# One comparison per token tile in the expert slot list, and the token number moved into the one-hot rows

## The chip, the cores and the metric

The kernel runs on one core of a Trainium2 chip. The metric is the device time of one execution in microseconds; 1199.4 us is the median of three runs of the kernel before.

## The reference

Two transformer layers with adaptive layer norms, 2 sequences of 1024 tokens, width 256. The first layer's feed-forward picks 8 of 64 experts for each token. The change lies in the kernel's own way of computing this sum: it first writes down which token stands in which expert slot.

```
x = x + ga * attention0(layernorm(x) * (1 + ca) + sa)
h = layernorm(x) * (1 + cb) + sb
logits = h @ gate_w.T                      # 2048 tokens x 64 experts
topv, topi = jax.lax.top_k(logits, 8)
rw = softmax(topv)
W = zeros((N, 64)).at[arange(N)[:, None], topi].set(rw)
inter = silu(gate) * up                    # per expert
out = einsum('nei,ehi->nh', inter * W[:, :, None], dp_w)
# + shared expert; then the second layer (attention, retrieval experts, MLP)
```

## The kernel before

The 2048 tokens are 16 tiles of 128. Every (token, choice) pair gets a slot number; a slot is row `slot & 127` of slot tile `slot >> 7`, of which there are 192. The list of tokens by slot is made by TensorE: for each token tile and each of its 8 choices it multiplies a one-hot of the row (128 x 128, `op16`) with a one-hot of the slot tile that carries the token number (128 x 192, `oj16`), and adds all 128 products in one PSUM bank. VectorE makes the `oj16` planes, GpSimd the first three (`KP`) of the eight `op16` planes, and ScalarE the other five, as an absolute difference and then relu(1 - d). Three buffers rotate, and each engine waits for TensorE before it writes a buffer again. VectorE turns the finished list into indices, and GpSimd then starts the gathers of the expert stage (L1542), which need them.

Of the kernel before, what the change touches and what calls it, by code (L numbers as in the profile page):

```python
# [12 lines left out]
F16 = mybir.dt.float16  # L13
ALU = mybir.AluOpType
ACT = mybir.ActivationFunctionType
AX = mybir.AxisListType

P = 128
BATCH, SEQ, D = 2, 1024, 256
T = BATCH * SEQ  # L20
NT = T // P
# [6 lines left out]
E0, I0, TOPK = 64, 64, 8  # L28
SLOTS = (T * TOPK + E0 * (P - 1)) // P
UNITS0 = (SLOTS + 1) // 2  # L30
# [16 lines left out]
def bc(ap, axis, n):  # L47

    v = ap.unsqueeze(axis)
    shape = list(v.shape)  # L50
    shape[axis] = n
    return v.to_broadcast(shape)
# [13 lines left out]
def build(nc, a):  # L66
# [13 lines left out]
    def sb(stack, name, shape, dt=F32):  # L80
        return stack.enter_context(nc.sbuf_tensor(name, shape, dt))

    with ctx:
# [532 lines left out]
        with ExitStack() as st:  # L616
# [230 lines left out]
            slots = sb(st, "slot", [P, NT * TOPK], I32)  # L847
            part_i = sb(st, "slot_part", [P, NT * TOPK], I32)
            row_f = sb(st, "slot_row", [P, NT * TOPK])
            tile_f = sb(st, "slot_tile", [P, NT * TOPK])  # L850
            nrow_f = sb(st, "minus_row", [P, NT * TOPK])
            spread = sb(st, "spread", [P, 2 * UNITS0])
            w8 = sb(st, "weights8", [P, NT, TOPK])
            w_scr = sb(st, "weight_scratch", [P, 4, E0])
# [5 lines left out]
            iota16 = sb(st, "iota16", [P, 2 * UNITS0], F16)  # L860
            tokf = sb(st, "token_of", [P, NT])
# [12 lines left out]
            op16, oj16 = [], []  # L874
# [22 lines left out]
            s_cnt, s_q, s_end, s_past, s_eb, s_regs, s_rank, s_slot, s_op, s_oj, s_l, s_idx, s_gate, s_wt, s_dist, s_opa = \  # L897
# [9 lines left out]
            T_BANK = (0, 2, 4, 4)  # L907
            L_BANK = (6, 7, 6, 7)
            S_BANK0 = (2, 3, 6, 7)
            KP = 3  # L910

            def pt_count(t):

# [4 lines left out]
            with nc.Block() as block:  # L918
# [248 lines left out]
                def _(act):  # L1167
# [17 lines left out]
                    for t in range(NT + 1):  # L1185
                        if t < NT:
                            n = (t % TB + 1) * P
# [8 lines left out]
                        if v in hi_blocks:  # L1196
# [3 lines left out]
                            n = (v % TB + 1) * P  # L1200
# [22 lines left out]
                    def distances(t):  # L1223
                        if t >= 3:
                            act.wait_ge(s_l, t - 2)
                        for k in range(KP, TOPK):
                            n = t * TOPK + k
                            last = nc.scalar.activation(op16[t % 3][:, k, :], iota16[:, 0:P], ACT.Abs,
                                                        bias=nrow_f[:, n:n + 1])
                        last.then_inc(s_dist, 1)  # L1230

                    def hits(t):
                        act.wait_ge(s_dist, t + 1)
                        nc.scalar.activation(op16[t % 3][:, KP:, :], op16[t % 3][:, KP:, :], ACT.Relu, bias=1.0,
                                             scale=-1.0).then_inc(s_opa, 1)

                    def shared_out(t):
                        act.wait_ge(s_shd_p, t + 1)
# [11 lines left out]
                    for i in range(UNITS0 + 1):  # L1250
                        u = i
                        if u < UNITS0:
# [7 lines left out]
                            for n in range(2):  # L1260
                                last = nc.scalar.copy(gus[:, u % 2, n, :], big[:, bass.ds(values4[2 * (u % 2) + n], D)])  # L1261
# [18 lines left out]
                def _(dve):  # L1280
                    link = c_link(dve)
# [46 lines left out]
                    for t in range(NT + 1):  # L1328
                        if t < NT:
                            n = (t % TB + 1) * P  # L1330
# [8 lines left out]
                        if t >= 1:  # L1339
                            u = t - 1  # L1340
                            n = min(u % TB + 1, 4) * P
# [24 lines left out]
                    for n in range(BATCH):  # L1366
                        dve.wait_ge(s_rank, n + 1)
                        last = nc.vector.tensor_tensor(key[:, n * TB:(n + 1) * TB, :],
                                                       ps[:, n, :].rearrange("p (t e) -> p t e", t=TB),
                                                       m16[:, n * TB:(n + 1) * TB, :], ALU.mult)  # L1370
                    link(last)
                    for t in range(NT):
                        last = nc.vector.max(pos[:, t, :], key[:, t, :])
# [5 lines left out]
                    nc.vector.tensor_copy(row_f[:, :], part_i[:, :]).then_inc(s_slot, 1)  # L1379
                    dve.wait_ge(s_slot, 1)  # L1380
                    link(nc.vector.tensor_scalar(part_i[:, :], slots[:, :], 7, None, ALU.logical_shift_right))
                    link(nc.vector.tensor_copy(tile_f[:, :], part_i[:, :]))

                    def one_hot_tiles(t):
                        if t >= 3:
                            dve.wait_ge(s_l, t - 2)
                        for k in range(TOPK):
                            n = t * TOPK + k
                            last = nc.vector.tensor_scalar(oj16[t % 3][:, k, :], iota16[:, :], tile_f[:, n:n + 1],
                                                           tokf[:, t:t + 1], ALU.is_equal, ALU.mult)  # L1390
                        last.then_inc(s_oj, 1)

                    one_hot_tiles(0)
                    dve.wait_ge(s_end, 1)
# [106 lines left out]
                @block.gpsimd  # L1501
                def _(pool):
                    ints = lrep[:, :, :].rearrange("p t e -> p (t e)").bitcast(I32)
                    made = chain("c_pool", pool)
                    nc.gpsimd.iota(ints[:, 0:2 * UNITS0], pattern=[[1, 2 * UNITS0]], base=0, channel_multiplier=0)
                    made(nc.gpsimd.iota(ints[:, 2 * UNITS0:2 * UNITS0 + NT], pattern=[[P, NT]], base=1,
                                        channel_multiplier=1))
                    made(nc.gpsimd.memset(ones16[:, :], 1.0))
                    made(nc.gpsimd.memset(later16[:, :], float(P)))
                    nc.gpsimd.affine_select(tri16[:, :], ones16[:, :], pattern=[[1, P]], base=0, channel_multiplier=-1,  # L1510
                                            compare_op=ALU.is_ge, fill=0.0).then_inc(s_cst, 1)
                    nc.gpsimd.affine_select(later16[:, :], later16[:, :], pattern=[[1, E0]], base=-1,
                                            channel_multiplier=-1, compare_op=ALU.is_ge, fill=0.0).then_inc(s_cst, 1)
                    nc.gpsimd.tensor_copy(tokf[:, :], ints[:, 2 * UNITS0:2 * UNITS0 + NT])
                    made(nc.gpsimd.iota(ints[:, 512:512 + 2 * UNITS0], pattern=[[0, 2 * UNITS0 // NT], [P, NT]], base=1,
                                        channel_multiplier=1))
                    nc.gpsimd.tensor_copy(spread[:, :], ints[:, 512:512 + 2 * UNITS0])
                    nc.gpsimd.tensor_copy(iota16[:, :], ints[:, 0:2 * UNITS0]).then_inc(s_cst, 1)
                    pool.wait_ge(s_cst, 3)
                    ln_pool(pool, 1)  # L1520
                    for g in range(NG):
                        cols = slice(g * GW, (g + 1) * GW)
                        pool.wait_ge(s_shs, g + 1)
                        nc.gpsimd.tensor_tensor(sh_in[:, cols], sh_silu[:, cols], sh_up[:, cols],
                                                ALU.mult).then_inc(s_shp, 1)
                    pool.wait_ge(s_shp, NG)
                    pool.wait_ge(s_slot, 1)
                    for t in range(NT):
                        if t >= 3:
                            pool.wait_ge(s_l, t - 2)  # L1530
                        for k in range(KP):
                            n = t * TOPK + k
                            last = nc.gpsimd.tensor_scalar(op16[t % 3][:, k, :], iota16[:, 0:P], row_f[:, n:n + 1],
                                                           None, ALU.is_equal)
                        last.then_inc(s_op, 1)
                    pool.wait_ge(s_idx, 1)
                    pool.wait_ge(s_xst, 16 * NG)
                    for u in range(UNITS0):
                        if u >= 4:
                            pool.wait_ge(s_t, u - 3)  # L1540
                        for i in range(2):
                            nc.gpsimd.indirect_dma_start(  # L1542
                                xg[:, u % 4, i, :], None, row_dram,
                                bass.IndirectOffsetOnAxis(ap=idxg[:, 2 * u + i:2 * u + i + 1].bitcast(U32), axis=0))\
                                .then_inc(s_xg[u % 4], 16)
                    pool.wait_ge(s_gu, UNITS0)
                    for n in range(2):
                        pool.wait_ge(s_yst[n], 16 * (UNITS0 // 2))
                    for t in range(NT):
                        if t >= 2:  # L1550
                            pool.wait_ge(s_ac, t - 1)
                        for k in range(TOPK):
                            n = t * TOPK + k
                            nc.gpsimd.indirect_dma_start(  # L1554
                                yg[:, t % 2, k, :], None, y_dram,
                                bass.IndirectOffsetOnAxis(ap=slots[:, n:n + 1].bitcast(U32), axis=0))\
                                .then_inc(s_yg[t % 2], 16)
                        if t in (5, 9, 13):
                            ln_pool(pool, 2, ((t - 5) // 4,))
# [1265 lines left out]
```

## Time and profile before

| | before |
|---|---|
| device time, three runs | 1198.74, 1199.4, 1199.93 us |
| span of the profiled execution | 1256.3 us |
| TensorE busy | 933.2 us (74%) |
| VectorE busy | 861.6 us (69%) |
| ScalarE busy | 555.8 us (44%) |
| GpSimd busy | 519.0 us (41%) |
| first `oj16` instruction starts | 167.3 us |
| first gather of the expert stage starts | 204.9 us |

The span is that of one execution under the profiler and is longer than the timed ones; times inside it are read from its own start. Busy shares are averages over stages with different limits. In the rows, PE is TensorE, DVE is VectorE, ACT is ScalarE and POOL is GpSimd. `op16` and `oj16` lie in the tile that the profile calls `room`.

### The profile page before, as it was taken

Reading aid. Unit: us, or ns where it says so; the run is one execution under the profiler, and the core shown is the slowest. Engines: PE = TensorE matmul, PEld = TensorE weight load, DVE = VectorE, ACT = ScalarE, POOL = GpSimd, SP = SyncE. Lnnn points to the kernel's source line nnn. Section 1 sums busy time; section 2 is a strip of 40 time slices with the busy share of each in tenths; the row PEclk is TensorE's granted clock in tenths of the full one; section 3 lists DMA queues with packets and bytes.
Section 4 is the critical chain, followed back from the end, with each engine's and each line's share of the span. In section 5 each row is a group of like instructions: output and inputs, shape, how many; then the busy total and the mean of one; then the engine's idle time right before and its main releaser. Section 6 shows DMA issues by size and latency. Waiting matters only on the chain. (4 is left out here: it accounts for less than half of the span.)

```text
span 1256.3 us, 16890 instructions
## 1 busy us (share of the span) xinstructions
PE 933.2 (74%) x5172; PEld 596.7 (47%) x5172; DVE 861.6 (69%) x2535; ACT 555.8 (44%) x1243; POOL 519.0 (41%) x532
## 2 busy tenths in 40 slices
PE   7899865778787878400000898999998889999887
PEld 6666744556565656200000442333332357778565
DVE  6478794577776766346554498888889378967465
ACT  3322285445454445200000446777777563443553
POOL 3200078666666664667676443111121144353000
PEclk9999975898998899555555899999999999999899
DMA  4061333555555555633233451223311310110001
GB/s 153 19 248 34 77 94 80 160 175 166 178 176 173 170 172 172 188 88 97 82 100 88 133 172 58 69 72 84 86 40 27 109 38 26 38 51 14 1 17 51
DMA packets 74522, 124.97 MB, mean 99 GB/s; under 512 B 12282, under 2 KB 52288, under 8 KB 73024
## 3 DMA queue, kind: packets, MB, share of 16 engines
q1 hardware_dynamic: 58944, 81.80, 21.3%
q0 software_dynamic: 15360, 41.96, 12.0%
q8 instruction: 42, 0.69, 0.2%
q14 instruction: 48, 0.39, 0.1%
q10 hardware_dynamic: 128, 0.13, 0.1%
HBM read 83.80 MB, written 35.66 MB: 95 GB/s over the span
## 5 line engine op out<-in xcount | busy, mean ns | idle before, releaser
L1542 POOL DMA_INDIRECT h_t<-modulated_rows,ga_rows x192 | 181.6, 946 | 110.8 <-PE ps L1120 52.2
L2023 DVE CUSTOM_DVE_ANT_0 masked<-ps,causal 128x128 f32<-128x128 f32 (+7 forms) x256 | 181.1, 754 | 41.7 <-PE ps L1828 40.7
L1554 POOL DMA_INDIRECT big<-expert_rows,slot x128 | 125.5, 981 | 63.3 <-issue 39.0
L1132 PE MATMUL ps<-h_t,xn 128*128 128x128 f32 x768 | 113.4, 295 | 40.6 <-issue 40.4
L145 PE MATMUL ps<-consts,xn 128*128 128x128 f32 x128 | 21.4, 322 | 156.3 <-issue 107.0
L2003 ACT ACTIVATE xn<-ps 128x512 f32<-128x512 f32 (+3 forms) x256 | 111.7, 512 | 44.3 <-PE ps L1850 43.4
L1132 PEld LDWEIGHTS ps<-h_t,xn 128*128 128x128 f32 x768 | 102.0, 207 | 49.2 <-issue 49.0
L1461 DVE SCALAR_TENSOR_TENSOR xn<-big,weights,xn 128x256 f32<-128x256 f32 x128 | 62.3, 487 | 80.5 <-DMA big<-expert_rows,slot 64.8
L1264 ACT COPY h_t<-ps 128x512 f32<-128x512 f32 x96 | 56.0, 583 | 111.1 <-PE ps L1120 72.6
L151 ACT ACTIVATE h_t<-ps,modc 128x512 f32<-128x512 f32 x24 | 17.4, 777 | 174.2 <-DVE modc L1485 105.8
L145 PEld LDWEIGHTS ps<-consts,xn 128*128 128x128 f32 x128 | 17.9, 168 | 161.2 <-issue 112.9
L1438 DVE TENSOR_TENSOR rows_b<-rows_b,ps 64x128 f32<-64x128 f32 x192 | 55.8, 291 | 52.9 <-ACT rows_b L1270 43.5
L1447 DVE COPY h_t<-ps 128x512 f32<-128x512 f32 x96 | 66.4, 691 | 36.9 <-PE ps L1145 28.2
L1850 PE MATMUL ps<-qk 99*128 99x512 bf16 (+3 forms) x288 | 86.6, 333 | 5.4 <-ACT xn L2003 3.1
L1145 PE MATMUL ps<-xn,rows_b 64*128 64x256 f32 x384 | 72.2, 451 | 18.1 <-issue 17.8
L1828 PE MATMUL ps<-qk 96*128 96x512 bf16 (+3 forms) x288 | 74.6, 327 | 11.8 <-DVE hmax L2023 9.4
L1120 PE MATMUL ps<-consts,h_t 128*128 128x128 f32 x384 | 68.2, 305 | 8.4 <-DMA h_t<-modulated_rows,ga_rows 8.4
L119 POOL TENSOR_TENSOR rstd<-veps,minus_half 128x4 f32<-128x4 f32 x16 | 17.3, 1080 | 133.1 <-DVE veps L130 132.9
L1261 ACT COPY xn<-big 128x256 f32 x192 | 67.6, 401 | 7.8 <-issue 7.0
L1433 DVE COPY xn<-room 64x256 f32 x192 | 61.4, 320 | 8.4 <-DMA room<-in_down 7.1
L1796 POOL TENSOR_SCALAR_AFFINE_SELECT rzb<-rzb 128x512 f32<-128x512 f32 x24 | 15.2, 634 | 124.5 <-ACT rzb L2003 124.5
L1120 PEld LDWEIGHTS ps<-consts,h_t 128*128 128x128 f32 x384 | 44.1, 151 | 42.2 <-issue 42.2
(321 smaller groups left out, 2195.4 us busy)
## 6 DMA issues: line engine op xcount, KB each, us to landing
expert_rows<-h_t SPq DMA_DIRECT2D x96, 256.0 KB
qk<-qk_parts SPq DMA_DIRECT2D x72, 128.0 KB, 2.7
big<-in_gu SPq DMA_DIRECT2D x8, 1024.0 KB, 11.6
qk_parts<-parts SPq DMA_DIRECT2D x16, 384.0 KB, 2.6
raw<-in_mlp SPq DMA_DIRECT2D x16, 384.0 KB, 3.1
room<-in_down SPq DMA_DIRECT2D x4, 1024.0 KB, 10.9
h_t<-modulated_rows,ga_rows POOLq DMA_INDIRECT x192
h_t<-qk_parts SPq DMA_DIRECT2D x24, 128.0 KB, 2.7
```

Source lines behind the costliest of these rows:

```text
L1120: last = nc.tensor.transpose(ps[:, u % 2, (i * KC + c) * P:(i * KC + c + 1) * P], xg[:, u % 4, i, c * P:(c + 1) * P], ident)
L1132: last = nc.tensor.matmul(ps[:, 2 + u % 2, i * P:(i + 1) * P], gus[:, u % 2, i, c * P:(c + 1) * P], hs[:, u % 2, (i * KC + c) * P:(i * KC ...
L1145: last = nc.tensor.matmul(ps[:, 4 + 2 * (u % 2) + i, 0:D], its[i * H:(i + 1) * H, u % 2, :], downs[i * H:(i + 1) * H, u % 2, :], start=Tru ...
L1261: last = nc.scalar.copy(gus[:, u % 2, n, :], big[:, bass.ds(values4[2 * (u % 2) + n], D)])
L1447: nc.vector.tensor_copy(ys[:, u % 2, :, :], ps[:, 4 + 2 * (u % 2):6 + 2 * (u % 2), 0:D]).then_inc(s_ye, 1)
L1461: link(nc.vector.scalar_tensor_tensor(xn[:, t, :], yg[:, t % 2, k, :], w8[:, t, k:k + 1], xn[:, t, :], ALU.mult, ALU.add))
L1542: nc.gpsimd.indirect_dma_start(xg[:, u % 4, i, :], None, row_dram, bass.IndirectOffsetOnAxis(ap=idxg[:, 2 * u + i:2 * u + i + 1].bitcast(U ...
L1554: nc.gpsimd.indirect_dma_start(yg[:, t % 2, k, :], None, y_dram, bass.IndirectOffsetOnAxis(ap=slots[:, n:n + 1].bitcast(U32), axis=0))\
L1828: last = nc.tensor.matmul(out, qs[v % 3][0:KR, h, i * P:(i + 1) * P], ks[v % 3][0:KR, h, lo:lo + wd], start=True, stop=True)
L1850: last = nc.tensor.matmul(out, ks[v % 3][0:KM, h, j * P:(j + 1) * P], qs[v % 3][0:KM, h, q0 * P:q0 * P + wd], start=True, stop=True)
L2003: nc.scalar.activation(p_tile(at, h)[:, 0:w], ps[:, ST + s % 3, 0:w], ACT.Exp, scale=HD ** -0.5).then_inc(s_exp, 1)
L2023: nc.vector.tensor_tensor_reduce(masked[:, at % 2, 0:k], ps[:, bank:bank + (k + GW - 1) // GW, :] .rearrange("p a n -> p (a n)")[:, 0:k], ...
```

## The change

VectorE no longer makes eight `oj16` planes with eight tensor-scalar instructions per token tile; it compares the 192 tile numbers with the eight slot tiles of each token in one tensor-tensor instruction of 8 x 192 float16 elements, both inputs broadcast. The token number is no longer in `oj16` but in `op16`: GpSimd's and VectorE's rows are multiplied by it in the same instruction, and ScalarE's relu takes the token number as bias and its negative as scale. VectorE makes one `op16` plane (plane 3), GpSimd keeps planes 0 to 2, and ScalarE makes planes 4 to 7.

```diff
-            tile_f = sb(st, "slot_tile", [P, NT * TOPK])
+            tile16 = sb(st, "slot_tile16", [P, NT * TOPK], F16)
+            ntok = sb(st, "minus_token", [P, NT])
...
-            KP = 3
+            KP, KA = 3, 4
...
-                        for k in range(KP, TOPK):
+                        for k in range(KA, TOPK):
                             n = t * TOPK + k
                             last = nc.scalar.activation(op16[t % 3][:, k, :], iota16[:, 0:P], ACT.Abs,
                                                         bias=nrow_f[:, n:n + 1])
...
-                        nc.scalar.activation(op16[t % 3][:, KP:, :], op16[t % 3][:, KP:, :], ACT.Relu, bias=1.0,
-                                             scale=-1.0).then_inc(s_opa, 1)
+                        nc.scalar.activation(op16[t % 3][:, KA:, :], op16[t % 3][:, KA:, :], ACT.Relu,
+                                             bias=tokf[:, t:t + 1], scale=ntok[:, t:t + 1]).then_inc(s_opa, 1)
...
-                    link(nc.vector.tensor_copy(tile_f[:, :], part_i[:, :]))
+                    link(nc.vector.tensor_copy(tile16[:, :], part_i[:, :]))
...
-                        for k in range(TOPK):
+                        for k in range(KP, KA):
                             n = t * TOPK + k
-                            last = nc.vector.tensor_scalar(oj16[t % 3][:, k, :], iota16[:, :], tile_f[:, n:n + 1],
-                                                           tokf[:, t:t + 1], ALU.is_equal, ALU.mult)
-                        last.then_inc(s_oj, 1)
+                            nc.vector.tensor_scalar(op16[t % 3][:, k, :], iota16[:, 0:P], row_f[:, n:n + 1],
+                                                    tokf[:, t:t + 1], ALU.is_equal, ALU.mult)
+                        nc.vector.tensor_tensor(oj16[t % 3][:, :, :], bc(iota16[:, :], 1, TOPK),
+                                                bc(tile16[:, t * TOPK:(t + 1) * TOPK], 2, 2 * UNITS0),
+                                                ALU.is_equal).then_inc(s_oj, 1)
...
+                    nc.gpsimd.tensor_scalar(ntok[:, :], tokf[:, :], -1.0, None, ALU.mult)
...
                             last = nc.gpsimd.tensor_scalar(op16[t % 3][:, k, :], iota16[:, 0:P], row_f[:, n:n + 1],
-                                                           None, ALU.is_equal)
+                                                           tokf[:, t:t + 1], ALU.is_equal, ALU.mult)
```

## Rows read from the trace of the kernel before

**Rows 1.** Groups by line and shape, 160 to 206 us: busy, mean | idle before.
```profile
L1533 POOL TENSOR_SCALAR room<-iota,slot_row 128x128 f16<-128x128 f16 x48 | 33.5, 716 | 0.1
L1389 DVE TENSOR_SCALAR room<-iota,slot_tile,token_of 128x192 f16<-128x192 f16 x128 | 32.8, 333 | 0.0
...
L1109 PE MATMUL ps<-room 128*128 128x192 f16 x128 | 23.0, 360 | 9.5 <-ACT room L1234 3.8 <-POOL room L1533 3.0 <-DVE room L1389 2.8
```

**Rows 2.** GpSimd's row instructions: duration min/median/max in ns, first and last start.
```profile
L1533 POOL TENSOR_SCALAR room<-iota,slot_row x48: 594/744/749, 168.7 to 201.7; 128x128 f16<-128x128 f16 x48
```

**Rows 3.** Timeline, 1031 to 1041 us: start, length (us), engine, instruction.
```profile
1030.95 2.13 DVE L490 TENSOR_TENSOR i_i_lo<-swap,i_i_hi 128x512 fp32r<-128x512 f32 x2
1031.02 1.52 POOL L2457 CAST de_hi<-de_t 128x1024 fp32r<-128x1024 f32 x1
...
1037.63 1.05 POOL L2459 CAST ue_hi<-ue 128x1024 fp32r<-128x1024 f32 x1
```

**Rows 4.** VectorE's two-input subtraction of the same stage: duration min/median/max in ns.
```profile
L490 DVE TENSOR_TENSOR i_i_lo<-swap,i_i_hi x32: 683/808/2202, 1031.0 to 1165.5; 128x512 fp32r<-128x512 f32 x32
```

## The prediction

> Where the change acts, GpSimd sets the pace. Between 168.7 and 202.3 us it makes 48 row instructions with no gap, 33.5 us for 16 tiles, 2.1 us a tile, while VectorE needs 32.8 us for its 128 and TensorE stands idle for 9.5 us [rows 1]. Expert gathers start only after this list, so what the stage loses or gains passes to the end.
>
> The change takes eight instructions a tile from VectorE and gives back one of 8 x 192 elements and one row instruction; ScalarE gets one row fewer. GpSimd keeps its three rows and gets a second operation and a second scalar operand in each. So the relief falls on engines that did not set the pace: by itself it is worth about nothing.
>
> What moves is how the two engines disturb each other. A row instruction took 594 ns at best and 744 in the middle [rows 2], so GpSimd already pays some 0.3 us a tile beside VectorE's one-input comparisons. The new comparison reads two tiles from SBUF. Elsewhere two such instructions of 512 elements took 2.13 us beside GpSimd, against 0.68 us at best for one, and the GpSimd cast beside them took 1.52 us against 1.05 alone [rows 3, 4]. At 0.68 us per 512 elements the new comparison needs about 2.0 us, with its row 2.2; stretched by half as much as there, it is 2.6. I take 2.4 us a tile for the slower of the two engines, 0.3 us above now: 16 x 0.3 = 5 us more. The second operation on GpSimd has no row here; at 0.1 us it would add another 5 us and stands in the range.
>
> The strongest way to the other side: the comparison runs two elements a cycle, near 1.1 us, VectorE then rests half of each tile, and row instructions fall towards 594 ns, 1.8 us a tile, 16 x 0.3 = 5 us less: 1194.5 us.
>
> I predict 1204.5 us, range 1196 to 1217; faster by over 0.2% 0.22, within 0.2% 0.23, slower by over 0.2% 0.55.

## The result

The change made the kernel slower by 26 us.

| | before | after |
|---|---|---|
| device time, median | 1199.13 us (4 runs, 1198.74 to 1199.93) | 1225.17 us (4 runs, 1223.83 to 1226.68) |
| ratio | | 1.0213, 95% interval 1.0196 to 1.0229 |
| first gather of the expert stage starts | 204.9 us | 230.0 us |
| GpSimd's 48 rows, busy | 33.5 us | 59.0 us |

The profiled execution of before (1256.3 us) had a longer expert stage than its timed runs can have had (192 gathers from 204.9 to 493.8 us, against 230.0 to 469.7 us after), so the two spans are not compared, only the list stage ahead of it. That stage ends 25.1 us later, which is nearly the whole loss of 26.0.

The groups by line and shape of the kernel after, 160 to 240 us, in the columns of [rows 1]:

```profile
L1537 POOL TENSOR_SCALAR room<-iota,slot_row,token_of 128x128 f16<-128x128 f16 x48 | 59.0, 1241 | 0.1
L1392 DVE TENSOR_TENSOR room<-iota,slot_tile 128x1536 f16<-128x1536 f16 x16 | 28.0, 1747 | 0.0
L1110 PE MATMUL ps<-room 128*128 128x192 f16 x128 | 23.4, 364 | 34.7 <-POOL room L1537 34.7
...
L1390 DVE TENSOR_SCALAR room<-iota,slot_row,token_of 128x128 f16<-128x128 f16 x16 | 7.1, 445 | 21.4 <-PE ps L1110 21.3
```

VectorE's own work is hardly shorter: a comparison of 1.75 us and a row of 0.3 to 0.5 us make 2.0 to 2.1 us a tile, as its eight instructions did before (32.8 us for 16 tiles). It idles 21.4 us because it waits for TensorE to free a buffer, and TensorE waits for GpSimd. GpSimd's 48 rows went from 33.5 to 59.0 us, still with no gap, and every long wait of TensorE is for them (34.7 us of idle time, all released by L1537; in [rows 1] it was 9.5 us shared by three engines).

The rows themselves, first all of them (durations min/median/max, first and last start; compare [rows 2]), then those of short windows. 16 of the 48, one for each comparison, took over 2 us:

```profile
L1537 POOL TENSOR_SCALAR room<-iota,slot_row,token_of x48: 785/787/2357, 168.5 to 226.7; 128x128 f16<-128x128 f16 x48
...
L1537 POOL TENSOR_SCALAR room<-iota,slot_row,token_of x2: 788/788/788, 183.5 to 184.3; 128x128 f16<-128x128 f16 x2
...
L1537 POOL TENSOR_SCALAR room<-iota,slot_row,token_of x1: 2042/2042/2042, 185.1 to 185.1; 128x128 f16<-128x128 f16 x1
...
L1537 POOL TENSOR_SCALAR room<-iota,slot_row,token_of x1: 2182/2182/2182, 187.1 to 187.1; 128x128 f16<-128x128 f16 x1
...
L1537 POOL TENSOR_SCALAR room<-iota,slot_row,token_of x3: 787/787/787, 225.1 to 226.7; 128x128 f16<-128x128 f16 x3
```

The timeline of the same stretch has VectorE's two comparisons (start, length) and the tiles that TensorE takes:

```profile
182.81 1.46 PE L1110 MATMUL ps<-room 128*128 128x192 f16 x8 [3.51 <-POOL room L1537]
184.31 0.46 DVE L1390 TENSOR_SCALAR room<-iota,slot_row,token_of 128x128 f16<-128x128 f16 x1 [2.99 <-PE ps L1110]
184.70 1.75 DVE L1392 TENSOR_TENSOR room<-iota,slot_tile 128x1536 f16<-128x1536 f16 x1
...
185.14 1.46 PE L1110 MATMUL ps<-room 128*128 128x192 f16 x8 [0.86 <-POOL room L1537]
...
186.86 1.75 DVE L1392 TENSOR_TENSOR room<-iota,slot_tile 128x1536 f16<-128x1536 f16 x1
...
190.11 1.46 PE L1110 MATMUL ps<-room 128*128 128x192 f16 x8 [3.51 <-POOL room L1537]
```

Two things are to be seen. First, a row that meets nothing takes 787 ns, where it took 594 at best before: by the theory below, the second operation. Second, a row that starts during a comparison ends 0.7 us after the comparison's end, whatever time it started: the one of 185.1 lasts 2.04 us, to 187.1 (the comparison ends at 186.4), the next lasts 2.18 us, to 189.3 (the comparison ends at 188.6). So next to nothing of the row gets done while the comparison runs. In return the comparison is never stretched here. The pattern repeats every two tiles (182.81 to 190.11 us): 7.3 us, or 3.65 us a tile, against 2.1 before.

The theory from the two traces: (1) GpSimd is shut out while VectorE's comparison of two SBUF inputs runs, and (2) the second operation costs 0.19 us a row. In numbers: 48 x 0.192 = 9.2 us for (2); 59.0 - 48 x 0.787 = 21.2 us of waiting for (1); and the waiting beside VectorE's short instructions that is gone, 33.5 - 48 x 0.595 = 4.9 us. 9.2 + 21.2 - 4.9 = 25.5 us, which is what the rows grew by (33.5 to 59.0). The rivals: the second operation is the whole cost, or any long VectorE instruction does the harm, not its second SBUF input.

The Trainium skill's page "SBUF — State Buffer", section "Who interferes with whom", says that a VectorE instruction with two SBUF inputs contends with a GpSimd instruction that reads SBUF, and that one with a single SBUF input, outside the modes that take both of VectorE's port pairs, does not. The rows above agree with the first half; the third experiment tries both.

### The profile page after: what moved, and what is told of

Read it like the earlier page. It is cut to its first block and busy times, and to the rows that moved or that the text cites. A ratio compares the mean times of both kernels' runs of the same rounds, so it can differ in the third digit from the quotient of the medians.

```text
span 1225.0 us, 16779 instructions
## 1 busy us (share of the span) xinstructions
PE 912.6 (74%) x5172; PEld 585.1 (48%) x5172; DVE 870.3 (71%) x2439; ACT 565.1 (46%) x1227; POOL 545.1 (45%) x533
## 5 line engine op out<-in xcount | busy, mean ns | idle before, releaser
L1133 PE MATMUL ps<-h_t,xn 128*128 128x128 f32 x768 | 103.7, 279 | 0.0
L1133 PEld LDWEIGHTS ps<-h_t,xn 128*128 128x128 f32 x768 | 95.4, 196 | 0.6 <-issue 0.6
L1121 PE MATMUL ps<-consts,h_t 128*128 128x128 f32 x384 | 64.6, 293 | 38.7 <-DMA h_t<-modulated_rows,ga_rows 38.2
L1436 DVE COPY xn<-room 64x256 f32 x192 | 70.1, 365 | 9.0 <-DMA room<-in_down 7.6
L1441 DVE TENSOR_TENSOR rows_b<-rows_b,ps 64x128 f32<-64x128 f32 x192 | 55.8, 291 | 25.2 <-ACT rows_b L1271 21.4
L1146 PE MATMUL ps<-xn,rows_b 64*128 64x256 f32 x384 | 68.0, 431 | 1.4 <-issue 1.4
```

The lines of the kernel that those rows point to most:

```text
L1121: last = nc.tensor.transpose(ps[:, u % 2, (i * KC + c) * P:(i * KC + c + 1) * P], xg[:, u % 4, i, c * P:(c + 1) * P], ident)
L1133: last = nc.tensor.matmul(ps[:, 2 + u % 2, i * P:(i + 1) * P], gus[:, u % 2, i, c * P:(c + 1) * P], hs[:, u % 2, (i * KC + c) * P:(i * KC ...
L1146: last = nc.tensor.matmul(ps[:, 4 + 2 * (u % 2) + i, 0:D], its[i * H:(i + 1) * H, u % 2, :], downs[i * H:(i + 1) * H, u % 2, :], start=Tru ...
L1436: last = nc.vector.tensor_copy(downs[n * H:(n + 1) * H, u % 2, :], room[0:H, bass.ds(values4[2 * (u % 2) + n], D)])
```

## The experiments

All four ran on one chip; the kernel before took 1198.11 us there (7 runs).

### One operation again in GpSimd's rows

```diff
                             last = nc.gpsimd.tensor_scalar(op16[t % 3][:, k, :], iota16[:, 0:P], row_f[:, n:n + 1],
-                                                           tokf[:, t:t + 1], ALU.is_equal, ALU.mult)
+                                                           None, ALU.is_equal)
```

> The changed kernel, but GpSimd's three rows go back to one operation (compare only), so the token number is left out of planes 0 to 2; VectorE keeps its one 8 x 192 comparison. Theory (each GpSimd row that meets VectorE's two-input comparison waits until it has ended; the second operation costs 0.787 - 0.595 = 0.19 us a row on top): the rows that meet no comparison fall from 787 to about 595 ns, those that meet one stay near 1.9 us, the stage loses 48 x 0.19 = 9 us, and the kernel takes about 1216 us, still 17 us above before. Rival (the second operation is the main cost, and what looks like waiting is its slow path): rows fall back to 745 ns and the kernel to about 1200 us.

Measured: 1234.91 us, ratio 1.0312 (1.0289 to 1.0334). Slower than the change, which neither theory expected. The stage itself did as expected:

```profile
L1537 POOL TENSOR_SCALAR room<-iota,slot_row 128x128 f16<-128x128 f16 x48 | 50.2, 1066 | 0.1
...
L1537 POOL TENSOR_SCALAR room<-iota,slot_row x48: 596/601/2401, 169.1 to 218.7; 128x128 f16<-128x128 f16 x48
```

The rows take 50.2 us in place of 59.0, 8.8 less, with a median of 601 ns and long cases of up to 2.4 us still there. 50.2 - 48 x 0.601 = 21.4 us of waiting, against 21.2 with the second operation: the waiting does not depend on it. What spoils the total comes later. The edit leaves the token number out of three of eight planes, so their slots all point to the first row, and the gathers of the expert stage take longer. They run from 221.9 to 480.3 us, 258.4 us, against 239.7 us after the change:

```profile
L1546 POOL DMA_INDIRECT h_t<-modulated_rows,ga_rows x192: 941/946/1231, 221.9 to 480.3; - x192
...
  PE ps L1121: 23.3, 16
```

The stage is read from this run, the total is not; without the 18.7 us that the gathers lost it would be some 1216 us (an estimate: 1234.9 - 18.7), which is what the theory gave. That the repeated rows are what makes the gathers slower is not shown.

### A second operation in the kernel before

```diff
+                    nc.gpsimd.memset(one_f[:, :], 1.0)
...
                             last = nc.gpsimd.tensor_scalar(op16[t % 3][:, k, :], iota16[:, 0:P], row_f[:, n:n + 1],
-                                                           None, ALU.is_equal)
+                                                           one_f[:, 0:1], ALU.is_equal, ALU.mult)
```

> The kernel before, but GpSimd's rows also multiply by a column of ones; VectorE keeps its eight one-input instructions a tile. Theory: a row grows by 0.19 us, to about 0.94 us beside VectorE and 0.787 alone, the stage by 48 x 0.19 = 9 us, and the kernel takes about 1208 us, a third of the loss. Rival (the second operation is the main cost): most of the 26 us is here, 1220 us or more.

Measured: 1207.76 us, ratio 1.0073 (1.0056 to 1.0089), first gather at 215.0 us.

```profile
L1535 POOL TENSOR_SCALAR room<-iota,slot_row,one_f 128x128 f16<-128x128 f16 x48 | 42.3, 893 | 0.1
...
L1535 POOL TENSOR_SCALAR room<-iota,slot_row,one_f x48: 784/867/1166, 170.2 to 211.6; 128x128 f16<-128x128 f16 x48
```

The rows grew from 33.5 to 42.3 us. The second operation alone costs some 9 us, a third of the loss; as the main cause it is out. Of the 42.3 us, 4.5 are more than 48 x 0.787: VectorE's short one-input instructions still hold rows up a little.

### The same comparison with one input in PSUM

```diff
+                    link(nc.vector.tensor_copy(ps[:, 0, 0:2 * UNITS0], iota16[:, :]))
...
-                        nc.vector.tensor_tensor(oj16[t % 3][:, :, :], bc(iota16[:, :], 1, TOPK),
+                        nc.vector.tensor_tensor(oj16[t % 3][:, :, :], bc(ps[:, 0, 0:2 * UNITS0], 1, TOPK),
```

> The changed kernel, but the 192 tile numbers are copied once to a free PSUM bank and the same 8 x 192 comparison reads them from there, so it has one SBUF input in place of two; same length, same output. Theory (two SBUF inputs are what shuts GpSimd out): the comparison stays near 1.75 us, GpSimd's rows lose the cases of 2.0 to 2.2 us and stay at 0.79 to 0.95, the stage takes 16 x about 2.5 us, and the kernel takes about 1206 us. Rival (any long VectorE instruction that writes SBUF holds GpSimd up): rows of 2 us stay and the kernel takes about 1225 us.

Measured: 1204.13 us, ratio 1.0048 (1.003 to 1.0067), first gather at 209.8 us.

```profile
L1538 POOL TENSOR_SCALAR room<-iota,slot_row,token_of 128x128 f16<-128x128 f16 x48 | 37.6, 798 | 0.1
L1393 DVE TENSOR_TENSOR room<-ps,slot_tile 128x1536 f16<-128x1536 f32 x16 | 27.9, 1743 | 0.0
...
L1538 POOL TENSOR_SCALAR room<-iota,slot_row,token_of x48: 785/788/874, 169.6 to 206.4; 128x128 f16<-128x128 f16 x48
```

The comparison is as long as ever, 1743 ns, and no row takes over 874 ns. The 48 rows need 37.6 us, which is 48 x 0.787 within 0.2 us: no waiting is left. Moving one input out of SBUF gave back some 20 us of the 26 (1.0213 to 1.0048 of before). That is cause (1), and it is the second SBUF input that does it, not the length of the instruction or its writes. What is left in the rows, 37.6 against 33.5 us, is the second operation less the gain beside it (9.2 - 4.9 = 4.3 us). By the Trainium skill's rule just told, a single SBUF input leaves GpSimd alone unless VectorE takes both of its port pairs; for this comparison the trace agrees. It does not hold for every instruction with one SBUF input here: beside VectorE's short ones a row of the kernel before took 744 ns in place of 594, and no trace says in which mode they ran.

### The comparison cut in eight

```diff
-                        nc.vector.tensor_tensor(oj16[t % 3][:, :, :], bc(iota16[:, :], 1, TOPK),
-                                                bc(tile16[:, t * TOPK:(t + 1) * TOPK], 2, 2 * UNITS0),
-                                                ALU.is_equal).then_inc(s_oj, 1)
+                        for k in range(TOPK):
+                            n = t * TOPK + k
+                            last = nc.vector.tensor_tensor(oj16[t % 3][:, k, :], iota16[:, :],
+                                                           tile16[:, n:n + 1].to_broadcast([P, 2 * UNITS0]),
+                                                           ALU.is_equal)
+                        last.then_inc(s_oj, 1)
```

> The changed kernel, but the comparison of two SBUF inputs is cut in eight instructions of 192 elements, the same elements in all. Theory (GpSimd waits for the end of the one instruction that runs when it asks): no row waits longer than some 0.3 us, rows take 0.8 to 1.1 us, and the kernel takes about 1212 us (1206 to 1216). Rival (GpSimd is starved for as long as two-input work goes on, however it is cut): rows of 2 us stay, and the kernel takes 1225 us or more.

Measured: 1221.13 us, ratio 1.0185 (1.0168 to 1.0202), above the 1206 to 1216 that the theory gave.

```profile
L1540 POOL TENSOR_SCALAR room<-iota,slot_row,token_of 128x128 f16<-128x128 f16 x48 | 55.0, 1159 | 0.1
...
L1540 POOL TENSOR_SCALAR room<-iota,slot_row,token_of x48: 787/1176/5445, 169.6 to 223.8; 128x128 f16<-128x128 f16 x48
...
L1540 POOL TENSOR_SCALAR room<-iota,slot_row,token_of x1: 5445/5445/5445, 175.1 to 175.1; 128x128 f16<-128x128 f16 x1
...
L1540 POOL TENSOR_SCALAR room<-iota,slot_row,token_of x1: 787/787/787, 192.1 to 192.1; 128x128 f16<-128x128 f16 x1
...
L1540 POOL TENSOR_SCALAR room<-iota,slot_row,token_of x1: 1247/1247/1247, 192.9 to 192.9; 128x128 f16<-128x128 f16 x1
...
L1540 POOL TENSOR_SCALAR room<-iota,slot_row,token_of x1: 1180/1180/1180, 194.1 to 194.1; 128x128 f16<-128x128 f16 x1
```

```profile
175.36 2.22 DVE L1394 TENSOR_TENSOR room<-iota,slot_tile 128x192 f16<-128x192 f16 x8
177.51 0.30 DVE L1390 TENSOR_SCALAR room<-iota,slot_row,token_of 128x128 f16<-128x128 f16 x1
...
177.74 2.22 DVE L1394 TENSOR_TENSOR room<-iota,slot_tile 128x192 f16<-128x192 f16 x8
...
191.03 1.46 PE L1110 MATMUL ps<-room 128*128 128x192 f16 x8 [1.71 <-POOL room L1540]
...
192.76 2.42 DVE L1394 TENSOR_TENSOR room<-iota,slot_tile 128x192 f16<-128x192 f16 x8
...
194.21 1.46 PE L1110 MATMUL ps<-room 128*128 128x192 f16 x8 [1.71 <-POOL room L1540]
```

The part of the theory that says GpSimd waits only for the instruction that is running fell. One row lasted 5.4 us, from 175.1 to 180.5: it got nowhere during 16 short comparisons, which VectorE sent back to back until 179.96, with one short row of its own between them. In the later tiles a tile settles at 3.2 us (191.03 to 194.21), against 3.65 with the comparison in one piece: of its three rows one takes 0.79 us as alone, the others 1.18 and 1.25. So the waiting does fall, to some 0.85 us a tile from 1.33, though the eight pieces take 2.42 us and not 1.75. The long rows of the first tiles use up much of that gain, and the rows as a whole save 4 us of 59. What decides whether a row gets in between the short comparisons stays open. The 5.4 us row had started 0.3 us before the first of its comparisons, and was then held up by all 16; the rows of 1.18 and 1.25 us started while the comparisons were already running. That is two cases side by side, not a tried cause.

## Why the prediction was wrong

It forecast slower by 5 us, 1204.5 us with a range of 1196 to 1217; the kernel took 1225.17 us against 1199.13, slower by 26.

The main cause of the outcome: while VectorE runs its new comparison, whose two inputs both lie in SBUF, GpSimd's row instruction stands still. GpSimd is the engine that sets the pace there. A row alone takes 787 ns; the 16 that start during a comparison take 2.0 to 2.4 us and end 0.7 us after it. That adds 21.2 us over 16 tiles (59.0 us of rows less 48 x 0.787). With the 192 tile numbers read from PSUM instead, so that one SBUF input is left, the same comparison took 1743 ns as before, no row took over 874 ns, and the kernel took 1204.13 us, some 20 us less.

- That GpSimd sets the pace, and that what VectorE and ScalarE save is worth nothing by itself: right. VectorE saved next to nothing (2.0 to 2.1 us a tile, as before) and now idles 21.4 us in the stage, waiting for buffers that TensorE can only free once GpSimd's rows are there.
- That a delay of the list passes to the end in full: right. The first gather moved by 25.1 us, the kernel by 26.0.
- That the disturbance between the two engines decides: right, and so is the direction.
- **The step that failed** is the size of that disturbance. The prediction took the new comparison at 2.0 us, stretched it by half as much as a pair of two-input subtractions seemed to be stretched elsewhere beside a GpSimd cast, and put the slower of the two engines at 2.4 us a tile, 0.3 above before. It treated the meeting as a sharing in which both engines slow down some, charged most of it to VectorE, and then took the slower engine and not the sum. Measured: the comparison takes 1.75 us and is not stretched, GpSimd pays it all, and a tile takes 3.65 us, 1.55 above before. The right sum sets GpSimd's own work and the time it stands still one behind the other: 3 x 0.787 + 1.33 (21.2 us over 16 tiles) = 3.7 us a tile. The 1.33 is less than the whole 1.75 because a row that is 0.4 us under way when the comparison starts goes on: one ran from 184.3 to 185.1 us in its usual 788 ns while the comparison started at 184.70.

The pair of subtractions in the kernel before, which the prediction read as 2.13 us for both, shows turns and not a stretch when the two are read one by one:

```profile
L490 DVE TENSOR_TENSOR i_i_lo<-swap,i_i_hi x1: 684/684/684, 1031.0 to 1031.0; 128x512 fp32r<-128x512 f32 x1
...
L490 DVE TENSOR_TENSOR i_i_lo<-swap,i_i_hi x1: 1525/1525/1525, 1031.6 to 1031.6; 128x512 fp32r<-128x512 f32 x1
```

The first took its usual 0.68 us, and the GpSimd cast that started 0.07 us after it took 1.52 us against 1.05, so it stood still for 0.47 us; the second took 1.53 us, most of it beside the cast. There each engine in turn waited for the other.

- The second operation in GpSimd's rows was guessed at 0.1 us a row and left out of the central sum. It costs 0.19 us (787 against 594 to 601 ns), 9.2 us in all; added alone to the kernel before, it made 1207.76 us of 1198.11. The rows were already on the engine that sets the pace, so the term belonged in the sum.
- Against these, 4.9 us were gained: the short one-input instructions beside which a row took 745 ns are gone but for one a tile.
- The rival that the comparison runs two elements a cycle, near 1.1 us, and frees GpSimd for a gain of 5 us: the comparison took 1.75 us. The gain did come, as the 4.9 us above, but the standing still and the second operation cost 30.4.

The Trainium skill's page "SBUF — State Buffer", section "SBUF: two separate sides", calls the pair of ports that the two engines share an exclusive lock and not a bandwidth split. The blocked rows agree, with next to nothing done during a comparison of 1.75 us. It also says that whichever starts first keeps the pair for its whole instruction; there the measurement decides, as the comparison of 184.70 started 0.4 us into a row of GpSimd and kept its 1.75 us. With one operation in GpSimd's rows a comparison that started 0.08 us into a row took 1.92 us:

```profile
L1392 DVE TENSOR_TENSOR room<-iota,slot_tile x1: 1923/1923/1923, 183.8 to 183.8; 128x1536 f16<-128x1536 f16 x1
```

So in these two cases a row holds VectorE up only near its start.

## What to carry to other kernels

Before merging short VectorE instructions into one that reads two SBUF tensors, look at what GpSimd does at that time: if it reads SBUF and sets the pace, add the merged instruction's time to its own, end to end (1.33 of the 1.75 us came through here). Keep one of the inputs in PSUM if a bank is free; cutting the instruction in pieces saves little (4 us of 26 here). And a second operation in a GpSimd tensor-scalar instruction is not free as a fused operation might seem: 0.19 us on 0.6 at 128 x 128.

## What was not expected of the hardware

- Short two-input comparisons, sent back to back, can shut GpSimd out for longer than one long one: with the comparison of 1536 elements cut in eight of 192, a row of 787 ns took 5.4 us behind 16 of them. In the later tiles rows got in between them (0.79, 1.18 and 1.25 us).
- VectorE can be the one that waits. In the kernel after, its first float16 row took 1389 ns (others 298 at least) from 167.05 us, beside a GpSimd multiplication of two SBUF tensors from 167.12 to 168.38 us, and ended within 0.1 us of it. Its median is 394 ns. The maximum of its durations shows it:

```profile
L1390 DVE TENSOR_SCALAR room<-iota,slot_row,token_of x16: 298/394/1389, 167.0 to 220.8; 128x128 f16<-128x128 f16 x16
...
167.12 1.26 POOL L1528 TENSOR_TENSOR room<-room 64x512 f32<-64x512 f32 x1 [0.45 <-ACT room L1219]
```

- With the token number left out of three of the eight planes, so that many gather indices repeat one row, the 192 gathers took 258.4 us in place of 239.7. Four timed runs of that kernel agree within 4 us, one of them was profiled, and the cause is not shown.
